# Bin-place products spread among scatter comparisons, and placing matmuls dealt out among message groups, in a two-layer graph kernel

## The diff under test

In VectorE's part, the ten products into `OHv`, which came in one run behind all 35 comparisons into `S`, are issued among them: per piece of seven comparisons, one product behind the first and one behind the fourth. In TensorE's part, the 35 placing matmuls, which came in one run ahead of the groups, are issued four at a time, one group's share ahead of each `add`. ScalarE copies the places out behind the nine relus and not ahead of them.

```diff
             def window(n, s):
                 counts(n)
-                placed(n)
                 for g in range(NGR):
                     relu(n, s, g)
+                placed(n)
...
-                pe.wait_ge(s_rdy, n + 1)
-                if not first:
-                    pe.wait_ge(s_row, n)
-                for k in range(WT):
-                    last = pe.matmul(ppl[:, :], OHv[:, k, :, :].rearrange("p c n -> p (c n)"), RK[:, k, :], start=(k == 0), stop=(k == WT - 1))
-                last.then_inc(s_pl, 1)
+
+            def placing(n, g):
+                if g == 0:
+                    pe.wait_ge(s_rdy, n + 1)
+                    if not (isinstance(n, int) and n == 0):
+                        pe.wait_ge(s_row, n)
+                for k in range(g * QT, g * QT + tiles(g)):
+                    last = pe.matmul(ppl[:, :], OHv[:, k, :, :].rearrange("p c n -> p (c n)"), RK[:, k, :], start=(k == 0), stop=(k == WT - 1),
+                                     skip_group_check=True)
+                if g == NGR - 1:
+                    last.then_inc(s_pl, 1)
...
                 for g in range(NGR):
                     sums(n, s, half, g)
                     if g:
+                        placing(n, g - 1)
                         add(n, g - 1)
+                placing(n, NGR - 1)
                 add(n, NGR - 1)
...
-                for k in range(WT):
-                    last = v.tensor_scalar(S[:, k, :], t["rowb"][:, :], dl[:, k:k + 1], None, ALU.is_equal)
-                last.then_inc(s_s, 1)
-                v.wait_ge(s_oh, n + 1)
-                for c, places in enumerate((slo, dlo)):
-                    for a, m in PIECES:
-                        v.tensor_tensor(OHv[:, a:a + m, c, :], OH[:, a:a + m, :], wide(places[:, a:a + m], m, NT), ALU.mult)
+                for a, m in PIECES:
+                    for k in range(a, a + m):
+                        last = v.tensor_scalar(S[:, k, :], t["rowb"][:, :], dl[:, k:k + 1], None, ALU.is_equal)
+                        if k == WT - 1:
+                            last.then_inc(s_s, 1)
+                        if k == a:
+                            v.wait_ge(s_oh, n + 1)
+                        if k in (a, a + 3):
+                            c, places = ((0, slo), (1, dlo))[k > a]
+                            v.tensor_tensor(OHv[:, a:a + m, c, :], OH[:, a:a + m, :], wide(places[:, a:a + m], m, NT), ALU.mult)
```

## The program it belongs to

```python
h = jnp.maximum(_layernorm(x), 0.0)
z = jnp.concatenate([h[src], edge_feat], axis=-1)          # layer 0
m = jax.nn.relu(z @ W1 + b1) @ W2 + b2
msum = jax.ops.segment_sum(m, dst, num_segments=n_nodes)
...                                                        # / degree, + h, layer norm, + x
rowEmb, colEmb = embeds[rows], embeds[cols]                # layer 1, rows = src, cols = dst
att = jnp.exp(jnp.clip(jnp.einsum('ehd,ehd->eh', q, k), -10.0, 10.0))
...                                                        # normalised by row, times v, summed by row
```

## Baseline

| | |
|---|---|
| time, median of 3 | 4049.6 us (4048.25 to 4054.19) |
| profiled execution | 4047.91 us, span 4046.1 us |
| busy PE / DVE / ACT / POOL | 2452.7 / 2699.3 / 818.1 / 2578.1 us |
| granted TensorE clock, mean | 0.767 |
| POOL gathers (L349) | 1,715, 1846.2 us, mean 1076 ns |

### Profiler output for the unedited kernel

How to read it: one execution, slowest core, us unless ns; L and a number is a source line. 1 busy time by engine, 2 the same in 40 slices (tenths; PEclk the granted TensorE clock), 3 DMA queues, 4 the chain that set the end, 5 groups by cost and what they waited for, 6 DMA issues and landing times. The chain is left out here.

```text
span 4046.1 us, 81434 instructions
## 1 busy us (share of the span) xinstructions
PE 2452.7 (61%) x28686; PEld 2020.7 (50%) x28686; DVE 2699.3 (67%) x7882; ACT 818.1 (20%) x2133; POOL 2578.1 (64%) x2415
## 2 busy tenths in 40 slices
PE   4455555555555555555555554577877787777875
PEld 3344433333333433333333344367777777776775
DVE  5556656666666566666666654678777787777876
ACT  1001101000000011010000001333433343333432
POOL 2777777777777777777777771045555555555554
PEclk9666677666666676676666666589999898999998
DMA  4333333333333333333333320143333333333333
GB/s 88 71 72 70 70 70 74 81 77 73 70 70 71 71 71 71 71 75 80 77 71 70 70 47 5 45 152 125 112 115 113 116 124 113 114 114 121 116 114 91
DMA packets 156519, 345.81 MB, mean 85 GB/s; under 512 B 70604, under 2 KB 78572, under 8 KB 149996
## 3 DMA queue, kind: packets, MB, share of 16 engines
q1 hardware_dynamic: 94888, 283.87, 26.1%
q0 software_dynamic: 55008, 56.63, 7.0%
q10 hardware_dynamic: 6372, 1.41, 0.2%
HBM read 329.85 MB, written 11.91 MB: 84 GB/s over the span
## 5 line engine op out<-in xcount | busy, mean ns | idle before, releaser
L349 POOL DMA_INDIRECT gathered<-a_table,ids x1715 | 1846.2, 1076 | 592.2 <-issue 522.3
L992 POOL TENSOR_TENSOR messages<-messages 128x476 f32<-128x476 f32 x343 | 336.7, 982 | 754.5 <-DVE messages L1037 754.5
L530 DVE TENSOR_TENSOR messages<-messages 128x256 f32<-128x256 f32 (+1 forms) x441 | 184.4, 418 | 759.2 <-ACT messages L388 758.3
L916 PE MATMUL kv_up<-qkv_parts,gathers 128*128 128x128 bf16 x7203 | 480.9, 225 | 0.0
L995 POOL TENSOR_TENSOR messages<-messages 128x476 f32<-128x476 f32 x343 | 390.8, 1139 | 62.9 <-POOL messages L992 62.9
L916 PEld LDWEIGHTS kv_up<-qkv_parts,gathers 128*128 128x128 bf16 x7203 | 429.5, 101 | 0.3
L953 ACT COPY scatter<-scatter_turned 128x896 bf16<-128x896 bf16 x343 | 310.9, 906 | 552.4 <-PE scatter_turned L903 552.4
L429 PE MATMUL places<-rank_onehots,bin_places 128*98 128x128 bf16 x1715 | 189.0, 308 | 349.8 <-DVE rank_onehots L523 349.8
L1012 DVE TENSOR_SCALAR gathers<-id_rows_spread,iota_part_from 128x1792 bf16<-128x1792 bf16 x343 | 383.7, 1119 | 23.4 <-DMA id_rows_spread<-id_rows 23.4
L443 PE MATMUL before_relu<-gathered,identity_f 128*128 128x256 f32 (+1 forms) x882 | 305.6, 433 | 153.2 <-DMA gathered<-a_table,ids 153.2
L1037 DVE TENSOR_TENSOR messages<-kv_up,messages 128x448 f32<-128x448 f32 x343 | 214.3, 625 | 255.6 <-ACT messages L965 255.6
(11 more groups left out here) (175 smaller groups left out, 3736.0 us busy)
## 6 DMA issues: line engine op xcount, KB each, us to landing
id_rows_spread<-id_rows SPq DMA_DIRECT2D x343, 448.0 KB, 3.6
edges_turned<-edge SPq DMA_DIRECT2D x196, 560.0 KB
gathered<-a_table,ids POOLq DMA_INDIRECT x1715, 2.4
qkv_table<-qkv_parts SPq DMA_DIRECT2D x1, 7200.0 KB, 25.6
a_table<-a_rows SPq DMA_DIRECT2D x13, 128.0 KB, 1.9
id_rows<-places_kept ACTq DMA_DIRECT2D x98, 12.2 KB
out<-x_nodes SPq DMA_DIRECT2D x1, 1536.0 KB
ids<-src SPq DMA_DIRECT2D x49, 17.5 KB
```

Of the source, the lines that this page charges most:

```text
L349: pool.indirect_dma_start(G[s][:, k * F:k * F + F], None, atable, bass.IndirectOffsetOnAxis(ids[s][:, 0, k:k + 1], 0)).then_inc(s_g[s][c], 16)
L916: last = pe.matmul(pkv[slot % 2][:, m * 2 * F:(m + 1) * 2 * F], GT[slot % 2][:, m, 1, :], t["qkv"][:, J * UB + m, part, F:3 * F], start=(p ...
L992: pool.tensor_tensor(m[:, :, 1, :], m[:, :, 0, :], top[:, :, 0, :], ALU.subtract).then_inc(s_r1, 1)
```

## Expected

The prediction took GpSimd's chain of gathers in layer 0 as the bound; 3.3 us saved a window, 160 us over 49 windows, from 4049.6 us, was to give the named 3893 us, between 3855 and 3990 us.

## On the chip

Run time went down by 3.9%.

The changed kernel takes 3892.1 us (median of 3, 3890.69 to 3892.25) against 4049.6 us: a ratio of 0.961, 95% interval 0.959 to 0.963. It is 157.5 us faster, 1 us from the forecast.

The account below looks back on a forecast made before the run.

Parts of the forecast that it names:

- What bounds the kernel: Layer 0: GpSimd's chain of gathers sets the pace, 48.4 us for a window's 35, while TensorE waits about 3 us.
- How long a gather is held: Gathers under bin-place products: one held 5.19 us, to 0.82 us past the run; after the change, at most 0.43 us lost.
- The size of the saving: Gathers meeting products, per window: about 1 us lost instead of 4.25 us, three or four gathers hit, saving 3.3 us.
- the sum of the forecast: Layer 0's gathers: 3.3 us saved a window, 160 us over 49 windows; the named time was 3893 us.
- The short stalls: Gathers that begin inside one product of the messages: shorter stalls of 0.2 us.
- Placing would bring little: TensorE's placing: 4 us moved, chain about 3 us shorter a window, but alone it would bring little.
- TensorE's own chain: TensorE's work per window without waits for gathered rows: some 45.5 us before, near 42.5 us after.
- The way to a slower kernel: Comparisons right behind a product keep GpSimd out: 10.3 us run stalls one gather, 6 us more a window, about 4340 us; slower 0.06.

## Afterwards

### Why the prediction was right, and where its terms were off

**The cause.** The ten products of one-hots with places ran back to back on VectorE for 4.3 us in every window of layer 0. The one gather of GpSimd's that began there waited for their end: 5.19 us instead of 0.94 us, 3.94 us lost in the mean. GpSimd, which issues 35 gathers a window and waits for nothing but that issue, sets the pace of layer 0, so each such loss was a loss of the kernel. With the products spread, a gather loses at most 0.41 us. With the products alone spread the kernel took 3893.9 us; with the whole change it took 3892.1 us. All gathers together became 157.1 us shorter, and the kernel 157.5 us.

The Trainium skill, page "SBUF — State Buffer", section "Who interferes with whom", says that a VectorE instruction with two SBUF inputs contends with a GpSimd instruction that reads SBUF, and that one with at most one SBUF input, outside the two-port modes, does not. The trace agrees: gathers read their ids from SBUF, and before the change, from 140 to 2280 us, they lost time under the products (173.3 us), the message subtractions (19.7 us) and the one-hot comparisons (5.5 us), all with two SBUF inputs. They lost next to none, before or after, under the comparisons with one (55 ns at most) and the reduction from PSUM (17 ns at most); no row shows in which mode these comparisons ran.

**What bounds the kernel: right.** The forecast took GpSimd's issue of gathers for the limit because GpSimd waited only for itself while TensorE waited 3 us a window for rows. A window took 48.4 us of GpSimd's time before and 45.2 us after.

**How long a gather is held: right, and tested by length.** The forecast said that the stall lasts to the end of a run of products. With the placing dealt out in all three cases, the kernel took 4040.3 us with one run of ten products, 4000.6 us with two runs of five, and 3892.1 us with single products (the kernel before took 4046.1 us beside the first two and 4049.6 us beside the third); the held gathers lost 3.73, 1.47 and 0.24 us each.

**The size of the saving: right only as a difference.** The forecast put a loss of 4.25 us a window before against about 1 us after, from three or four gathers hit a window. The 4.25 us were the longest case; the mean was 3.94 us, because a gather often begins some way into the run. After the change 120 gathers were hit in 44 windows, 2.7 a window, and lost 0.64 us, not 1 us. Both terms were about 0.3 us too high, and 3.94 - 0.64 = 3.3 us is the figure that was forecast; that the two errors cancel is luck. So is in part the last microsecond: the sum of the forecast, 160 us off 4049.6 us, gives 3889.6 us and not the 3893 us that it named. The loss under products fell by 191.4 - 31.1 = 160.3 us in the whole kernel, and 3.2 us came back elsewhere, 2.2 us of it under the one-hots. The short stalls that the forecast laid to products of the messages lie under subtractions, and took at most 0.25 us before the change.

**Placing would bring little: right.** With the placing dealt out alone, and the products still in one run, the kernel took 4040.3 us against 4046.1 us, and TensorE's waits for gathered rows rose from 3 to 6 us a window: the 3 us taken out of its chain became waiting.

**TensorE's own chain: too long.** The forecast gave TensorE's work 45.5 us a window before the change, waits for gathered rows taken off, and near 42.5 us after it. With the products alone spread, a window took 45.1 us from one row sum to the next, and TensorE still waited 0.9 us of that for rows, so its chain needed about 44.2 us. Its sums had become shorter as well (393 ns in place of 439 ns for the large ones, which bring the gathered rows in). Had the chain really needed 45.5 us, the placing would have been worth some 0.4 us a window. In the whole change the chain needed 45.1 us less 3.3 us of waits, 41.8 us: dealing out the placing took off 2.4 us and not 3 us. The same sums took 525 ns there, as the two groups brought ahead run slowly (1.06 us for two instructions against 0.59 us later in the window), so part of what was moved off the chain came back; GpSimd hides it.

The granted TensorE clock goes with these sums. A large sum took 0.63 us (median) at the lower of its two levels (1.2 GHz) and 0.38 us at the higher (2.4 GHz). Before the change 131 of 660 such sums began at the lower level, with the products alone spread 26 of 708, and in the whole change 405 of 710. In one window of the whole change the first two groups, from 1000.99 to 1004.78 us, ran at a granted clock of 0.50, 2.6 us of rank matmuls behind a wait of 5.51 us for VectorE's reduction; from 1012.4 to 1018.0 us it was 1.00. With the placing still in one run ahead of them, the groups of a window ran at 1.00 from 1010.66 to 1026 us, right behind its 35 matmuls. No run separates the clock from the order of the work.

**The way to a slower kernel: not taken.** The forecast feared that comparisons right behind a product would keep the gather waiting. They don't: a gather of the changed kernel that met a product at 1033.53 us lost 0.35 us and went on under the four comparisons behind it, and none lost over 0.41 us.

### What to carry to other kernels

Where an engine's issue of gathers sets the pace, look for single gathers several times the usual length (the longest against the median: 5195 against 945 ns here) and ask what VectorE was running just then. Breaking up the run of two-input products with one-input work that is there anyway cost VectorE nothing here (2699.3 us busy before, 2691.3 us after) and cut the wait from the rest of the run to the rest of one instruction. Not every run of two-input instructions holds a gather to its end, as the next section shows, so look for the long gathers first. A change to an engine that waits for the pacing one, as the placing here, turned into more waiting, and is worth measuring alone before it is kept for its speed.

### What the runs showed that was not expected

Two back-to-back runs of the same size hold a gather quite differently. Five products with 343 elements per partition held gathers for up to 2.13 us, to the run's end; the five one-hot comparisons of the same shape, also with two SBUF inputs, never held one for over 0.36 us, less than the 0.43 us from the start of one to the next. In the trace before, from 140 to 2140 us, 51 gathers lost over 20 ns under the one-hots, 32 of them with more one-hots of the run to come, and each went on at the end of the instruction that it met. This one began 0.09 us into the run and lost 0.30 us:

```profile
1194.22 1.24 POOL L349 DMA_INDIRECT gathered<-a_table,ids  x1 [0.30 <-issue]
...
1194.13 2.23 DVE L501 TENSOR_TENSOR bin_onehots<-bin_of,iota_rowb 128x343 bf16<-128x343 bf16 x5
```

The Trainium skill, page "SBUF — State Buffer", section "Terms", says that the shared port pair is held for the full instruction and that the loser fully blocks. The one-hots agree with that, while the products held it across five and ten instructions. It is not the order of the inputs, as the run with them exchanged shows (5196 ns for the longest gather). The operation, the strided output and the kind of the inputs (the one-hots have two broadcast ones, the products one) remain; no run separates them, and what makes the difference stays open.
